# Two attention layers with routed experts: one unrolled expert block per layer, and work moved between GpSimd, ScalarE and VectorE

### Which function is being tuned?

```python
x = x + attn_a(layernorm(x))        # 16 heads of 8, softmax(q k^T) v, output projection and bias
x = x + ffn(layernorm(x))
x = x + attn_b(layernorm(x))        # rotary q and k, causal mask: key <= query
x = x + ffn(layernorm(x))

def ffn(x):                          # 8 experts, each 128 -> 512 -> 128
    logits = xf @ wg.T + bg
    vals, idx = top_k(logits, 2)     # weights = softmax over the two that are kept
    for e in range(8):
        h = silu(xf @ Wgate[e].T) * (xf @ Wup[e].T)
        out = out + h @ Wdown[e].T * weights[:, e:e + 1]
```

### Which lines change?

Six things change together.

- The two expert blocks of a layer become one, fully unrolled over both halves: the second half's loads begin while the first half's tiles are still in work. A half has 39 tiles in place of 40. The tiles' weight columns are read into TensorE's registers every 4 tiles between the up and the down products.
- The causal mask of the transposed scores is no longer added by TensorE. GpSimd puts zeros into the masked places of the probabilities after the exponential, one instruction of 128x1024 elements in each step, and the product with the values waits for it.
- GpSimd still finds the scale of normalised rows, and now their shift by two more small instructions; the rows themselves are written by ScalarE.
- In the causal layer GpSimd only issues the gathers of expert rows; VectorE multiplies by the gate and adds, in two instructions for each of 16 tiles.
- The zeros for the expert tiles are written in 10 parts over steps 4 to 13 of the first attention, not in two at step 4; the down weights are loaded in 4 parts in steps 18 to 21, not at once at step 8, and the smaller weights at step 24.
- The mask of keys and its load are gone.

```diff
 EXPERTS = 8
 HIDDEN = 512
 CHUNKS = HIDDEN // P
-SLOT_TILES = 2 * H_TILES + EXPERTS
+SLOT_TILES = 2 * H_TILES + EXPERTS - 1
+ZERO_ROWS = 3
+ZERO_PARTS = (0, 3, 6, 9, 11, 13)
+ZEROS = HALVES * (len(ZERO_PARTS) - 1)
 EPS = 1e-5
...
                 sp.dma_start(self.consts[:, C_TRI:C_KEEP], d["consts"][:, C_TRI:C_KEEP])\
                   .then_inc(self.table_loaded, 16)
                 sp.wait_ge(zeros_made, 1)
-                for h in range(HALVES):
-                    rows = self.x_slots[h].rearrange("(p c r) d -> p c (r d)", p=P, r=8)
-                    sp.dma_start(rows, self.y_rows[:, :].unsqueeze(1)
-                                 .to_broadcast((P, SLOT_TILES // 8, 8 * D))).then_inc(self.zeroed, 16)
-            if t == 8:
+            if 4 <= t < 4 + ZEROS:
+                h, i = divmod(t - 4, ZEROS // HALVES)
+                first, end = ZERO_PARTS[i:i + 2]
+                rows = self.x_slots[h].rearrange("(c p r) d -> p c (r d)", p=P, r=ZERO_ROWS)
+                sp.dma_start(rows[:, first:end, :], self.y_rows[:, 0:ZERO_ROWS * D].unsqueeze(1)
+                             .to_broadcast((P, end - first, ZERO_ROWS * D))).then_inc(self.zeroed, 16)
+            if 18 <= t < 18 + DOWN:
+                part = slice((t - 18) * DOWN_COLS, (t - 17) * DOWN_COLS)
+                sp.dma_start(self.w_down[:, part], d["w_down"][:, part]).then_inc(rest_loaded, 16)
+            if t == 24:
                 for to, src in rest:
...
+        pool.tensor_tensor(shift[:, :], mean_var[:, :, 0], rstd[:, :], ALU.mult).then_inc(step, 1)
+        pool.wait_ge(step, NEWTON * b + 6)
+        pool.tensor_scalar(shift[:, :], shift[:, :], -1.0, None, ALU.mult).then_inc(step, 1)
+    def norm_rows(self, act, w, b, s, out):
+        act.wait_ge(s["newton_done"], NEWTON * (b + 1))
         for j in range(PAIR):
-            pool.tensor_scalar(out[:, j, :], self.X[:, PAIR * b + j, :], mean_var[:, j, 0:1], rstd[:, j:j + 1],
-                               ALU.subtract, ALU.mult).then_inc(s["rows_done"], 1)
+            act.activation(out[:, j, :], self.X[:, PAIR * b + j, :], ACT.Identity,
+                           bias=self.norm_shift[w][:, j:j + 1], scale=self.rstd[w][:, j:j + 1])\
+               .then_inc(s["rows_done"], 1)
     def ring(self, at, n, *dims):
...
-                                           self.q_shifted[g % 2][:, :], start=(k == 0),
-                                           stop=(k == 1 and not causal), skip_group_check=True)
-                        if causal:
-                            mm = pe.matmul(out[:, P:3 * P], self.ident_b[:, :], self.key_mask[:, :],
-                                           start=False, stop=True, skip_group_check=True)
+                                           self.q_shifted[g % 2][:, :], start=(k == 0), stop=(k == 1),
+                                           skip_group_check=True)
                     mm.then_inc(scoreT_done, 1)
                 def products(s, g):
...
-                        pe.wait_ge(probs_ready, 2 * (t - 2))
+                        if causal:
+                            pe.wait_ge(masked, t - 2)
+                        else:
+                            pe.wait_ge(probs_ready, 2 * (t - 2))
                         pe.wait_ge(v_ready, t - 2)
                         at_least(pe, out_used, t - 3)
...
+                    if g == 1 and next_batch(t) is not None:
+                        at_least(act, xaT_done, next_batch(t))
+                        self.norm_rows(act, "p", next_batch(t), norm, self.xn)
+                    if g == 2 and old is not None:
+                        self.norm_rows(act, "f", old, norm2, self.work[:, row_tiles(old), :])
                 for t in range(FIRST, LAST):
...
+                def mask(s, g):
+                    pool.wait_ge(probs_ready, 2 * (s + 1))
+                    diagonal = probs[g % 2][:, :, P:3 * P].rearrange("p j (k q) -> p j k q", k=2)
+                    pool.affine_select(diagonal, diagonal, [[0, QUAD], [0, 2], [1, P]], ALU.is_ge, 0.0,
+                                       base=0, channel_multiplier=-1).then_inc(masked, 1)
                 def body(t, g):
                     new, nxt = new_batch(t), next_batch(t)
...
                     if 0 <= t < STEPS:
                         values(t, g)
                     if rotary and g in (2, 3) and new is not None:
                         turn(new, g - 2)
                     if g == 0 and nxt is not None:
-                        at_least(pool, xaT_done, nxt)
-                        self.norm_rows(pool, "p", nxt, norm, self.xn)
+                        self.norm_newton(pool, "p", nxt, norm)
                     if g == 2 and old is not None:
-                        self.norm_rows(pool, "f", old, norm2, self.work[:, row_tiles(old), :])
...
+    def gather_apart(self, tag, half, rows):
+        DEEP = 4
+        gathered = [self.sem(f"{tag}_g_gathered{i}") for i in range(DEEP)]
+        first_added, summed = self.sem(f"{tag}_g_first_added"), self.sem(f"{tag}_g_summed")
+        self.summed = summed
+        y = [[rows[:, (2 * i + k) * D:(2 * i + k + 1) * D] for k in range(2)] for i in range(DEEP)]
+        first = half * H_TILES
+        def fetch(pool, n):
+            at_least(pool, summed, n - DEEP + 1)
+            for k in range(2):
+                pool.indirect_dma_start(
+                    y[n % DEEP][k], None, self.y_slots[half],
+                    bass.IndirectOffsetOnAxis(ap=self.slot[k][:, first + n:first + n + 1], axis=0))\
+                    .then_inc(gathered[n % DEEP], 16)
+        def add(dve, n):
+            t = first + n
+            dve.wait_ge(gathered[n % DEEP], 32 * (n // DEEP + 1))
+            for k, step in enumerate((first_added, summed)):
+                dve.scalar_tensor_tensor(out=self.X[:, t, :], in0=y[n % DEEP][k],
+                                         scalar=self.gate[k][:, t:t + 1], in1=self.X[:, t, :],
+                                         op0=ALU.mult, op1=ALU.add).then_inc(step, 1)
+                if k == 0:
+                    dve.wait_ge(first_added, n + 1)
+        def fetch_at(pool, s):
+            if s % 2 == 0 and 0 <= s < 2 * H_TILES:
+                n = s // 2
+                for ahead in range(DEEP - 1 if n else 0, DEEP):
+                    if n + ahead < H_TILES:
+                        fetch(pool, n + ahead)
+        def add_at(dve, s):
+            if s % 2 and 0 <= s < 2 * H_TILES:
+                add(dve, s // 2)
...
-        N = SLOT_TILES
+        N = HALVES * SLOT_TILES
...
-        slot_rows = lambda t: bass.ds(t * P, P)
-        x_slots, y_slots = self.x_slots[half], self.y_slots[half]
+        def slot_rows(slots, t):
+            half, i = divmod(t, SLOT_TILES)
+            return slots[half][i * P:(i + 1) * P, :]
...
+                for t in range(N + LATE):
+                    if t == SLOT_TILES:
+                        sp.wait_ge(self.scattered, 16 * 2 * H_TILES)
+                    if t < N:
                         at_least(sp, xT_done, t - LOADS + 1)
-                        sp.dma_start(xs[v], x_slots[slot_rows(t), :]).then_inc(loaded[v], 16)
-                    if not (isinstance(t, int) and t < LATE):
+                        sp.dma_start(xs[t % LOADS], slot_rows(self.x_slots, t)).then_inc(loaded[t % LOADS], 16)
...
+                for k in range(2):
+                    sp.wait_ge(stored[k], 16 * ((N + 1 - k) // 2))
+            @block.gpsimd
+            def _(pool):
+                for n in range(H_TILES):
+                    scatter(pool, n)
+                for k in range(2):
+                    pool.wait_ge(stored[k], 16 * ((SLOT_TILES + 1 - k) // 2))
+                for n in range(H_TILES):
+                    gather(pool, n)
             @block.tensor
             def _(pe):
-                cols = [None]
-                def body(t, v):
+                cols = {}
+                for t in range(N + 2):
                     one, two, three = stages(t)
-                    u = v % 2
-                    if v == 0:
-                        _, cols[0] = nc.values_load_multi_w_load_instructions(
-                            self.tile_cols[half][0:1, bass.ds(t, 5)], engines=[nc.tensor.engine],
-                            min_val=0, max_val=(EXPERTS - 1) * HIDDEN,
-                            skip_runtime_bounds_check_because="route() clamps them")
-                    e_new, e_old = cols[0][v + 1], cols[0][v]
+                    u = t % 2
                     if one:
-                        pe.wait_ge(loaded[v], 4 * (t - v) + 16)
+                        pe.wait_ge(loaded[t % LOADS], 16 * (t // LOADS + 1))
...
                         i = t - 1
+                        e = cols[i // GROUP][i % GROUP]
                         pe.wait_ge(xT_ready, 2 * i + 2)
...
+                    if t % GROUP == 0 and t < N:
+                        if t <= SLOT_TILES < t + GROUP:
+                            pe.wait_ge(routing.finished, 1)
```

(141 more changed lines are left out.)

15 lines of the change are left out of this document (6 added, 9 removed).

### What did one profiled run look like?

One profiled execution on the slowest core, in us unless ns is written; L12 is line 12 of the kernel. 1 busy time (PEld: TensorE's weight loads), 2 busy tenths in 40 slices (PEclk: granted clock), 3 DMA queues, 4 the chain that ended last, 5 costly groups with the idle time before them and its releaser, 6 DMA issues. The chain is left out here.

```text
span 1304.9 us, 27694 instructions
## 1 busy us (share of the span) xinstructions
PE 1131.6 (87%) x8357; PEld 883.2 (68%) x8396; DVE 795.6 (61%) x2142; ACT 570.2 (44%) x997; POOL 634.2 (49%) x1174
## 2 busy tenths in 40 slices
PE   4979998899589979997789999989995999899950
PEld 2657776576478868886457777766764788688840
DVE  4758889888465434453457777787754645354532
ACT  2546766566333323433145555545553333233420
POOL 5356653276136018810668885436650440388026
PEclk9979999999799999999689999999997999899975
DMA  5954433242012112211323333323310221122122
GB/s 169 330 182 146 141 118 107 73 135 76 13 57 88 44 45 67 68 42 30 111 84 114 110 98 96 104 74 93 121 40 19 73 74 42 46 72 64 44 68 78
DMA packets 136284, 116.15 MB, mean 89 GB/s; under 512 B 18560, under 2 KB 129920, under 8 KB 136064
## 3 DMA queue, kind: packets, MB, share of 16 engines
q1 hardware_dynamic: 128000, 98.20, 24.5%
q0 software_dynamic: 8192, 16.79, 4.3%
HBM read 63.54 MB, written 52.43 MB: 89 GB/s over the span
## 5 line engine op out<-in xcount | busy, mean ns | idle before, releaser
L970 DVE TENSOR_REDUCE row_max<-PS 128x2 f32<-128x512 f32 (+1 forms) x448 | 294.7, 686 | 27.2 <-PE PS L683 18.7
L955 ACT ACTIVATE scratch<-PS 128x1024 f32<-128x1024 f32 (+1 forms) x256 | 234.0, 916 | 87.2 <-PE PS L715 65.1
L1327 DVE TENSOR_TENSOR scratch<-PS,scratch 128x512 f32<-128x512 f32 x160 | 110.6, 691 | 195.7 <-PE PS L1280 191.2
L710 PE MATMUL PS<-q_shifted,k_heads 128*128 128x256 f32 x1024 | 208.0, 320 | 22.4 <-DVE q_shifted L1045 22.3
L1304 ACT ACTIVATE scratch<-PS 128x512 f32<-128x512 f32 x160 | 95.8, 599 | 284.0 <-PE PS L1269 284.0
L683 PE MATMUL PS<-k_heads,q_heads 128*128 128x512 f32 x448 | 196.0, 474 | 0.0
L710 PEld LDWEIGHTS PS<-q_shifted,k_heads 128*128 128x128 f32 x1024 | 158.6, 195 | 34.1 <-DVE q_shifted L1045 28.5
L1288 PEld LDWEIGHTS PS<-w_down,scratch 128*128 128x128 f32 x1280 | 167.8, 192 | 17.7 <-issue 3.9
L1147 POOL DMA_INDIRECT x_slots<-work,slot x128 | 125.2, 979 | 104.5 <-DVE gate L259 70.6
L1288 PE MATMUL PS<-w_down,scratch 128*128 x1280 | 169.2, 275 | 3.0 <-ACT scratch L1304 3.0
L1166 POOL DMA_INDIRECT y_rows<-y_slots,slot x96 | 94.3, 982 | 156.2 <-POOLq L1220 130.2
(11 more groups left out here) (155 smaller groups left out, 1911.3 us busy)
## 6 DMA issues: line engine op xcount, KB each, us to landing
q_heads<-q_rows SPq DMA_DIRECT2D x64, 256.0 KB, 2.6
k_heads<-k_rows SPq DMA_DIRECT2D x256, 64.0 KB, 2.3
scratch<-x_slots SPq DMA_DIRECT2D x160, 64.0 KB, 1.8
y_slots<-scratch SPq DMA_DIRECT2D x160, 64.0 KB, 1.6
q_rows<-qk_hi SPq DMA_DIRECT2D x32, 256.0 KB, 2.4
k_rows<-qk_hi SPq DMA_DIRECT2D x32, 256.0 KB, 2.7
x_slots<-y_rows SPq DMA_DIRECT2D x2, 2560.0 KB, 12.9
q_rows<-qk_lo SPq DMA_DIRECT2D x32, 128.0 KB, 3.2
```

Of the source, the lines that this page charges most:

```text
L710: mm = pe.matmul(out[:, at:at + S], self.k_heads[:, s % RING, j, k * P:(k + 1) * P], self.q_shifted[g % 2][:, :], start=(k == 0), stop=(k ...
L955: act.activation(probs[g % 2][:, 2 * part:2 * part + 2, left:2 * S], PS[:, KEYS_BANK + 2 * part:KEYS_BANK + 2 * part + 2, left:2 * S], ACT ...
L970: dve.tensor_reduce(self.row_max[g % 2][:, q, heads[0]:heads[-1] + 1, SHIFT_ROW:SHIFT_ROW + 1], out, AX.X, ALU.max).then_inc(max_ready, 1)
L1327: dve.tensor_tensor(hid[1 - u], PS[:, UP_BANK + 1 - u, :], sg[1 - u], ALU.mult)\
```

### How fast was the old version?

| | |
|---|---|
| time, median of 3 runs | 1311.42 us (1310.39 to 1314.28) |
| the profiled execution's own time | 1307.08 us |
| its span | 1304.9 us |
| TensorE busy | 1131.6 us (87%) |
| VectorE busy | 795.6 us (61%) |
| GpSimd busy | 634.2 us (49%) |
| ScalarE busy | 570.2 us (44%) |

### What was predicted before the run?

TensorE was taken to bound the kernel nearly everywhere the change acts. The terms 12 + 20 + 14 + 6 - 3 gave 49 us less; the stated forecast was 1261 us, range 1238 to 1288.

### Faster or slower?

Run time went down by 5.3%.

The changed kernel took 1242.40 us (median of 4 runs, 1239.60 to 1244.23) beside 1310.91 us for the kernel before on the same chip: a ratio of 0.9474, 95% interval 0.9446 to 0.9502, or 69 us less. The profiled execution took 1242.04 us, its span is 1240.3 us.

A forecast was written before the change was run, and what follows sets the result against it.

The forecast's parts named there:

- shorter experts: Expert blocks: four tiles fewer save 12 us, and closing both places where two blocks meet saves 20 us.
- a lighter causal attention: Causal attention: 256 mask products leave TensorE, 0.097 us each at least, so 25 us, of which 14 were counted.
- the first attention: First attention: spreading the writes of zeros gives back about 6 us; rows from ScalarE may cost 3.
- The joint: Where a layer's two expert blocks meet: the merged block closes both, about 10 us each, 20 us in all.
- Four tiles fewer: Expert blocks: at 3.05 us per tile, four tiles fewer save 12 us.
- register reads: Expert blocks: register loads placed between products may give some us more; no size, not in the sum.
- the 1.5 allowed: Causal attention: estimated 1.5 us for GpSimd's mask of 1024 elements per step; the nearest row, a fill, took 0.95 us.
- The way to slower: Causal steps: GpSimd's mask takes about 6 us, pacing steps at some 8.5 us; kernel about 1480 us; slower given 0.06.

### Why was the prediction right, and where its sizes were off?

The forecast was 49 us less, from shorter experts (32), a lighter causal attention (14) and the first attention (3). The kernel became 69 us faster (1242.4 us), and for the reason that was put first: four fifths of the gain, 51.5 of 64.6 us in the span, lie in the two expert stages. The main cause is that one unrolled block has neither the joint in its middle (23 us over the two layers) nor turns of a hardware loop (16.5 us). The second of these was not in the sum, and the time lies inside the stated range of 1238 to 1288 us by 4 us only: that it does is owed to the width of the range. (The sum itself gives 1262 us where 1261 was stated.)

- **The joint: 20 us forecast, about right.** The forecast priced the place where a layer's first expert block ends and its second begins at about 10 us in each layer. With the two blocks put back, both unrolled, the kernel took 1265.4 us, 23 to 25 us more. By the trace of the kernel before, the down products on either side of the joint stand 14.9 us apart (14.0 in the second layer), where tiles follow after 2.9; with the last tile of a block 0.5 us early and the next two 0.2 us late each, 12.0 and 11.0 us are lost. The pipeline drains, waits over 4 us for the next block's first load, and fills again at the lower of TensorE's two clock levels (granted clock 0.51 from 484 to 492 us, after 6 us with 1.2 us of work): 0.63 us per product where it is 0.39 at the full clock.
- **Four tiles fewer: 12 us forecast, right.** 4 x 2.90 = 11.6 us.
- **The turns of the loop: not in the sum, 16.5 us.** The prediction took 3.05 us per tile from a window's bytes as the price of a tile, and named register reads only as something that "may give us some more". That mean hid two numbers: 2.91 us for three tiles and 3.41 for the fourth. TensorE's loop makes nine passes of four tiles in each block of 40 (the loops "of 4 or 2 turns" named at the start are of 4 or 2 tiles to a turn), so it goes back eight times; the 32 long steps of the four blocks are 0.52 us too long on average, 16.5 us, and 16.5 + 23 + 11.6 = 51.1 us stand beside the experts' gain of 51.5. That it is the turn was shown by the kernel before with 12 tiles per turn in TensorE's loop alone: 12 us faster, the long step at every twelfth tile only. The moved register read was no cause: put back at the head of each group in unrolled code it cost nothing (1241.79 us beside 1242.40). What in the turn takes the time stays open. The starts of the tiles one by one in the first trace would have shown the 0.5 us before any run, though not its cause.
- **The causal attention: 14 us forecast, 11.3 measured, but by another sum.** The mask took GpSimd 1.12 us, less than the 1.5 allowed, and TensorE, busy for 19.84 us of 20 before, fell to 19.13: no more the only limit. The 32 steps with gathering gained 7.9 us, the steps after them about 1, and the last 16, where GpSimd also issues two scatters of 0.98 us each, lost 1.9; the fill ahead of the first step gained 4.8. The forecast took the mask's four weight loads in a step, 0.39 us, times 64 steps as 25 us, and counted on 14 of them. The gain came near 0.39 us a step only where nothing was gathered, routed or scattered: 0.31 in steps 32 to 35 (19.7 us before, 18.5 after). With gathering it was 0.25 on average, and in the last 16 steps a loss. With the mask back on TensorE and all else changed, the 64 steps took 314.8 us, as before (314.3), where they take 307.3 as changed: the mask's move shortens the steps, and it lengthens the last 16 (64.6 us with the mask on TensorE, as before); rows on ScalarE and additions on VectorE gain nothing in them without it. The stage took 5.0 us more with the mask back and not 7.5, because its fill and drain became shorter still. What the fill gained, 4.8 us (6.4 with the mask on TensorE, 1.9 with the additions on GpSimd), is therefore not due to the mask's move; which of the other changes gave it was not tried further.
- **Why the steps with gathering did not gain more.** They alternate between 5.6 us and 4.0 us. The long ones follow VectorE's additions, which run ahead of the next step's shifted queries; an addition that meets the mask lasts until the mask is done. That this sets the long steps is read from the trace, not tried apart, but one trace bears it out: with the mask on TensorE seven of these steps still took 6.0 to 6.4 us, just the seven in which an addition met another instruction of GpSimd. Moving the additions back is no way out: with them on GpSimd the kernel took 1256.4 us, 14 us more than as changed by the medians, TensorE waiting up to 2.5 us for a mask.
- **First attention: 3 us forecast, 1.9 in this pair of traces, a size that other traces do not hold to.** The same stage took 350.2 and 351.5 us in two traces with its old code and 345.4 to 349.7 in four with the new. Four steps around the burst of zeros took 28.2 us before and 17.8 after, but eight steps from 135 us on took 40.8 where they had taken 34.7: thirteen issues of small weights hold SyncE's queue from 136 to 142 us, GpSimd waits up to 6.7 us for a piece of weights issued behind them, and rows for TensorE come late by 2.2 us. Most other groups of four steps took 0.2 to 0.3 us more; TensorE waited for ScalarE's rows 11 times, 4.8 us in all. This stage was read from the traces alone.
- **The way to slower,** a mask at GpSimd's rate for normalised rows (6 us), did not come: one instruction of 1024 elements took 1.12 us, near the fill of that size (0.95 us).

### What carries over to other kernels?

Read a loop's cadence item by item, not as a mean over a window: a step that is longer every n-th time, with nothing named as its releaser, can be the turn of the loop. Change the items per turn to see whether the long step moves; if it does, its price is the number of times that the loop goes back. When two blocks of the same pipeline follow each other, price the joint as drain, first load and fill, the clock included. Work taken off the busiest engine gains only in the steps where that engine alone was the limit; count those steps, and look for what the receiving engine's queue puts ahead of the work.

### What did the runs show of the hardware?

A turn of TensorE's hardware loop, with a register read behind it, cost 0.52 us on average with 4 tiles in it, and 0.53 with 12 (0.4 to 0.7 over eight turns). The Trainium skill's "Runtime: NRT & Kernel Launch" (Instruction fetch mechanics) says that a taken branch to code outside the fetched pages must wait for a fetch; here the queue lists of the kernel before show no instruction packets from 403 to 440 us, where three such turns lie, so no fetch from memory shows as the cost of these turns; what does cost the time the records don't name.

Of two additions of VectorE with two SBUF inputs, the one ahead of GpSimd's mask took 0.34 us, and the next, begun at 707.5 us inside the mask (707.41 to 708.51 us), 1.11 us: it ended 0.1 us after the mask. (The first row holds both additions.)

```profile
707.17 1.48 DVE L1195 SCALAR_TENSOR_TENSOR X<-y_rows,gate,X 128x128 f32<-128x128 f32 x2
...
707.41 1.10 POOL L1117 TENSOR_SCALAR_AFFINE_SELECT scratch<-scratch 128x1024 f32<-128x1024 f32 x1 [0.53 <-ACT scratch L958]
```

Of all 32 additions in the causal layer 17 took 0.32 to 0.36 us. Fourteen of the other 15 began inside a mask and took 0.61 to 1.19 us, and each ended 0.14 to 0.15 us after the mask did; the last, of 1.27 us, began just before one. The Trainium skill's "GPSIMD Engine Reference" (Key points) says that the two engines contend where VectorE has two SBUF inputs; the trace agrees, and shows the size, up to the whole length of GpSimd's instruction. With the mask on TensorE the mean fell from 0.63 to 0.45 us, not to the 0.35 that I expected: seven of the 32 still took 0.71 to 0.78 us. All seven began inside a GpSimd addition of 128x256 elements for the rotary turn (0.73 to 0.80 us) and ended 0.15 us after it.
